# Weight sums moved to later blocks, and a recurrence kept in the state over its decay

**Trace summary.** One profiled execution on the slowest core, in us unless ns is written; L12 is line 12 of the kernel. 1 busy time (PEld: TensorE's weight loads), 2 busy tenths in 40 slices (PEclk: granted clock), 3 DMA queues, 4 the chain that ended last, 5 costly groups with the idle time before them and its releaser, 6 DMA issues.

```text
span 2538.1 us, 32871 instructions; the slowest of 8 cores (2522.1 to 2538.1 us)
## 1 busy us (share of the span) xinstructions
PE 2406.7 (95%) x11340; PEld 1438.4 (57%) x11504; DVE 1554.2 (61%) x2039; ACT 718.8 (28%) x1004; POOL 0.2 (0%) x4
## 2 busy tenths in 40 slices
PE   8999998999998999999998999999997889999996
PEld 6887777787873444444443444444444555555652
DVE  6666676656503456665554666545555678888886
ACT  4444444443412132232321232222121112211111
POOL 0000000000000000000000000000000000000000
PEclk9999999999999999999999999999998999999998
DMA  5888888999977777777899786777767975556650
GB/s 183 239 265 254 260 261 247 274 255 259 274 250 235 220 204 219 204 211 217 224 257 314 205 243 200 227 216 229 205 173 264 306 275 214 206 215 219 219 199 33
DMA packets 383300, 582.19 MB, mean 229 GB/s; under 512 B 17312, under 2 KB 271776, under 8 KB 368032
## 3 DMA queue, kind: packets, MB, share of 16 engines
q1 hardware_dynamic: 383136, 580.09, 76.0%
HBM read 355.62 MB, written 224.40 MB: 229 GB/s over the span
## 4 chain that ended last, share of the span: by engine, by line
PE 56%; DVE 15%; DMA 11%; SPq 8%; issue 5%; ACT 5%; DVEq 0%; ACTq 0%
PE pb L179 56%; SPq L197 8%; DVE CO L200 3%; DVE W L200 3%; DVE W L827 3%; DMA xcs<-CO 2%; DVE TS L200 2%; ACT CO L194 2%; DMA GRAW<-w_l 2%; DMA GRAW<-w_v 1%; DVE Z L200 1%; DMA wcs<-CO 1%; ACT GHL L194 1%; DVE GHL L200 1%; DMA GNC<-xfs 1%
## 5 line engine op out<-in xcount | busy, mean ns | idle before, releaser
L179 PE MATMUL pb<-XC,WC 128*128 128x512 bf16 x5267 | 1161.6, 380 | 24.9 <-DMA WC<-wcs 18.8
L179 PEld LDWEIGHTS pb<-XC,WC 128*128 128x128 bf16 x5376 | 526.7, 98 | 656.2 <-issue 28.3
L179 PE MATMUL pb<-WO,GHL 128*128 128x512 bf16 x1488 | 357.7, 381 | 20.2 <-DVE GHL L200 12.5
L179 PE MATMUL pb<-XH,WH 128*128 128x512 f32 x1024 | 282.6, 398 | 35.1 <-ACT WH L194 23.7
L179 PE MATMUL pb<-XL,WH 128*128 128x512 f32 x1024 | 279.2, 395 | 0.0
L179 PE MATMUL pb<-XH,WL 128*128 128x512 f32 x1024 | 276.9, 393 | 0.0
L179 PEld LDWEIGHTS pb<-WO,GHL 128*128 128x128 bf16 x1536 | 149.4, 99 | 168.1 <-issue 27.9
L179 PEld LDWEIGHTS pb<-XH,WH 128*128 128x128 f32 x1024 | 195.6, 192 | 80.6 <-issue 40.3
L179 PEld LDWEIGHTS pb<-XL,WH 128*128 128x128 f32 x1024 | 196.1, 191 | 41.4
L179 PEld LDWEIGHTS pb<-XH,WL 128*128 128x128 f32 x1024 | 194.9, 190 | 41.2
L194 ACT ACT_TABLE_LOAD x67 | 86.0, 1283 | 411.5 <-DVE GPS L524 383.8
(11 more groups left out here) (105 smaller groups left out, 1947.3 us busy)
## 6 DMA issues: line engine op xcount, KB each, us to landing
WC<-wcs SPq DMA_DIRECT2D x224, 512.0 KB, 7.2
wcs<-CO SPq DMA_DIRECT2D x224, 256.0 KB, 6.6
xcs<-CO SPq DMA_DIRECT2D x56, 512.0 KB, 5.2
XC<-xcs SPq DMA_DIRECT2D x28, 1024.0 KB, 16.5
xfs<-XF SPq DMA_DIRECT2D x16, 1024.0 KB, 6.9
GRAW<-w_l SPq DMA_DIRECT2D x32, 512.0 KB, 8.9
GRAW<-w_v SPq DMA_DIRECT2D x32, 512.0 KB, 8.6
zs<-ZOUT SPq DMA_DIRECT2D x16, 1024.0 KB, 14.5
```

The source lines that it names most:

```text
L179: return q.do("tensor", lambda e: e.matmul(out, lhsT, rhs, start=start, stop=stop), waits, inc)
```

**Old kernel.**

- median of 3 runs: 2542.9 us (2537.4 to 2568.53)
- profiled execution: 2539.63 us, span of its slowest core 2538.1 us
- TensorE busy: 2406.7 us (95%)
- VectorE busy: 1554.2 us (61%)
- ScalarE busy: 718.8 us (28%)
- DMA: 383300 packets, 582.19 MB; 271776 packets under 2 KB
- mean granted clock of the cores: 0.980 to 0.986

**Reference program.**

```python
# x: (8, 2048, 1024); D_INNER = 2048
def attn(x, omega, Win, Wl, bl, Wv, bv, Wout):
    xz = einsum('btd,ed->bte', x, Win)
    xi, z = split(xz, 2, axis=-1)
    lam = exp(-8 * softplus(omega) * sigmoid(einsum('bti,ji->btj', xi, Wl) + bl))
    v = einsum('bti,ji->btj', xi, Wv) + bv
    def step(h_prev, (x_t, v_t, lam_t)):
        vh = sum(v_t * h_prev); vv = sum(v_t * v_t)
        Qh = h_prev - 2.0 * v_t * (vh / vv)
        return lam_t * Qh + (1.0 - lam_t) * x_t
    h = scan(step, xi[:, 0], the other steps)
    return einsum('bti,di->btd', silu(z) * h, Wout)
x = layernorm(x + attn(x, ...))
x = layernorm(x + ffn(x))      # ffn: x rounded to 8 bits, ternary weights, bias
```

**Change tried.** The weight sums get a new table of places: three fewer in the xi blocks (up to 16), three more in the z blocks, of which eight now have two. The sums are stored and loaded in 2 KB runs, z in whole rows; three of the seven xi sums are loaded a quad later. The scan runs on the state divided by the decay since the chunk's start, so that its factor is a mask; per chunk A, K, M and Z (with silu(z) times the decay, G) are loaded, where K, A, W, N, S and Z were. A has two buffers. The low part of block 0 enters the output product after block 1. The last quad's stores come in chunks 1 and 2.

```diff
-    WAT = {p: 2 if 16 < p < 26 and p % 2 else 1 for p in range(3, 30)}
-    BUFS = [0 if n < 14 else n % 2 for n in range(32)]
+    WAT = {p: 1 for p in (3, 5, 6, 7, 9, 10, 11, 13, 14, 15, 16, 17, 19, 23, 27, 29)}
+    WAT.update({p: 2 for p in (18, 20, 21, 22, 24, 25, 26, 28)})
+    BUFS = [0 if n < 12 else 1 - n % 2 for n in range(32)]
...
-    d_wc = dram("wcs", [2, 8, 7, 128, 2, D], BF16)
-    d_z = dram("zs", [NCH, 128, NIC, L], F32)
+    d_wc = dram("wcs", [2, 8, 7, 2, 128, 2 * TB], BF16)
+    d_z = dram("zs", [NIC, 128, T], F32)
...
-            t_zst[ec - NIC] = dma(d_z[:, :, ec - NIC, :].rearrange("c p t -> p c t"),
-                                  ZOUT[:, :].rearrange("p (c t) -> p c t", c=NCH), "sz", w)
+            t_zst[ec - NIC] = dma(d_z[ec - NIC], ZOUT[:, :], "sz", w)
...
-            t = dma(d_wc[kind, jc, m][:, :, half * TB:(half + 1) * TB],
-                    out.rearrange("p (a t) -> p a t", a=2), sem, ws)
+            t = dma(d_wc[kind, jc, m, half], out, sem, ws)
...
-    for m in range(1, 7):
+    for m in range(1, 4):
         for part in range(2):
             load_xc(0, m, part)
...
+            if qi == 0 and m < 3:
+                load_xc(0, m + 4, 0)
+                load_xc(0, m + 4, 1)
...
     def values(qi, p):
...
+        t_g = tt(c3(gls), c3(gls), ge[:, :, 1:LA], AL.mult, (t_ge, t_gz[p]))
...
-        t_w0 = tt(WST[p][:, :], l0, starts(gv), AL.mult, (t_l0,))
-        t_w = tt(gv[:, :], gls[:, :], gv[:, :], AL.mult, (t_z, t_w0, t_a))
-        t_w = dve(lambda e: e.tensor_copy(starts(gv), WST[p][:, :]), (t_w,))
...
     def gram(c):
         ps = pb[7]
+        a = A[c % 2]
         for ic in range(NIC):
-            pe(ps[:, 0:LA], K[:, ic * L:(ic + 1) * L], A[:, ic * LA:(ic + 1) * LA], ic == 0, False,
+            pe(ps[:, 0:LA] if c else ps[:, 1:LA], K[:, ic * L:(ic + 1) * L],
+               a[:, ic * LA + (0 if c else 1):(ic + 1) * LA], ic == 0, ic == NIC - 1 and not c,
                (t_ld["K", c], t_ld["A", c], t_state, t_xt.get(c - 1), t_use.get(("e", c - 1)))
...
     def scan(c):
-        t_e = t_use["e", c] = tt(v3(W), v3(W), g, AL.mult, (t_gam[c], t_ld["W", c]))
-        if c:
-            l0 = L0[:, :].rearrange("p (i c) -> p i c", c=NCH)[:, :, c]
-            t_s = tt(ST1[:, :], l0, STATE, AL.mult, (t_state, t_l0))
-        t_e = t_use["N", c] = tt(W[:, :], W[:, :], NCT[:, :], AL.add, (t_e, t_ld["N", c]))
-        if c:
-            t_e = tt(v3(W)[:, :, 0], v3(W)[:, :, 0], ST1[:, :], AL.subtract, (t_e, t_s))
+        t_e = t_use["e", c] = tt(au, au, g, AL.mult, (t_gam[c], t_ld["A", c], t_use["A", c]))
+        t_e = t_use["M", c] = tt(au, au, v3(M), AL.add, (t_e, t_ld["M", c]))
         t_use["S", c] = dve(lambda e: e.tensor_tensor_scan(
-            W[:, :], LS[:, :], W[:, :], 0.0, AL.mult, AL.subtract), (t_e, t_ld["S", c]))
-        t_state = dve(lambda e: e.tensor_copy(STATE, v3(W)[:, :, L - 1]),
-                      (t_use["S", c], t_use["A", c]))
+            a[:, :], MASK[:, :], a[:, :], 0.0, AL.mult, AL.add), (t_e, t_state, t_mask))
...
-            if c + 1 < NCH:
-                load_c("W", c + 1, (t_use["Z", c],))
+            if c + 2 < NCH:
+                load_c("A", c + 2, (t_use["Z", c],))
...
     def mm_out(c, ic):
+        parts = [(ic, 0, 0), (ic, 0, D)] + ([(0, N, 0)] if ic == 1 else []) + ([(ic, N, 0)] if ic else [])
...
-                t_state = dve(lambda e: e.memset(STATE, 0.0), (t_xcmm[0],))
...
-        jobs += pieces(vals[p], 4) + [lambda p=p: put_values(NQ - 1, p)]
+        jobs += pieces(vals[p], 3)
...
+        if c == 1:
+            put("gkm", 0, NQ - 1)
+            put("gk", 1, NQ - 1)
...
+        if c == 2:
+            put("a", 0, NQ - 1)
+            put("ma", 1, NQ - 1)
```

More of the change, by code:

```diff
@@ L84, in build @@
+    d_g = dram("gs", [NCH, 128, NIC, L], F32)
     d_wos = dram("wos", [NIC, 128, 2 * D], BF16)
     d_wfs = dram("wfs", [NDC, 128, D], BF16)
-    pat = np.zeros((128, H), np.float32)
-    pat[:, ::L] = 1.0
     c_id = nc.inline_tensor(np.eye(128, dtype=np.float32), "c_ident")
     c_sl2 = nc.inline_tensor(np.tril(np.full((128, 128), -2.0, np.float32), -1), "c_sl2")
-    c_pat = nc.inline_tensor(pat, "c_pat")
     def at(name, shape, dt, kb):
         return nc.alloc_sbuf_tensor_at(name, shape, dt, offset=BASE + int(kb * KB))
-    QS = [at("QS%d" % h, [128, H], F32, 196.25 + 4 * h) for h in range(2)]
@@ L98, in build @@
[L98 to L112, removed]
+    LA = L + 1
+    QS = [at("QS%d" % h, [128, H], F32, 196.5 + 4 * h) for h in range(2)]
+    PL = at("PL", [128, NIC * NCH], F32, 204.5)
+    IDE = at("IDE", [128, 128], F32, 205.5)
+    IDB = at("IDB", [128, 128], BF16, 206)
+    CSL2 = at("CSL2", [128, 128], F32, 206.25)
@@ new lines, in build @@
+    COLS = at("COLS", [128, 3 * NIC], F32, 206.75)
+    WOM2 = at("WOM2", [128, NIC], F32, 207)
+    WOMN = at("WOMN", [128, NIC], F32, 207.0625)
+    ONE = at("ONE", [128, 1], F32, 207.25)
+    SCL = at("SCL", [128, 1], F32, 207.28125)
+    RSC = at("RSC", [128, 1], F32, 207.3125)
+    VVD = at("VVD", [128, 1], F32, 207.34375)
+    DVN = at("DVN", [128, 1], F32, 207.375)
+    DVP = at("DVP", [128, 1], F32, 207.40625)
+    STT = [at("STT%d" % i, [128, 16], F32, 207.4375 + 0.0625 * i) for i in range(2)]
@@ L130, in build @@
     CO = at("CO", [128, 8 * D], BF16, 136.25)
-    GRAW = [at("GRAW%d" % i, [128, 4, TB], F32, kb) for i, kb in enumerate((196.25, 188.25))]
-    XC_KB = [128, 0, 64, 16, 80, 32, 96]
+    GRAW = [at("GRAW%d" % i, [128, 4, TB], F32, kb) for i, kb in enumerate((196.5, 188.5))]
+    XC_KB = [128.0625, 0, 64, 16, 80, 32, 96]
     XC = [at("XC%d" % m, [128, NDC * 2 * TB], BF16, XC_KB[m]) for m in range(7)]
     RING = 6
-    WC_KB = [144.25, 148.25, 188.25, 152.25, 156.25, 160.25]
+    WC_KB = [144.25, 148.25, 188.5, 152.25, 156.25, 160.25]
     WC = [at("WC%d" % i, [128, 2 * D], BF16, WC_KB[i]) for i in range(RING)]
-    G2KB = [[112, 116, 120, 124, 164.25, 56],
-            [168.25, 172.25, 176.25, 180.25, 184.25, 60]]
-    GT = [[at("G%s%d" % (n, p), [128, H], F32, G2KB[p][i])
+    G2KB = [[112, 116, 120.03125, 124.0625, 164.25, 56],
+            [168.25, 172.25, 176.28125, 180.3125, 184.3125, 60]]
+    GT = [[at("G%s%d" % (n, p), [128, 8 * LA if n in ("GE", "RE") else H], F32, G2KB[p][i])
            for i, n in enumerate(("LS", "GE", "RE", "NC", "PS", "V"))]
           for p in range(2)]
-    WST = [at("WST%d" % p, [128, 8], F32, 207.3125 + 0.03125 * p) for p in range(2)]
-    PAT = at("PAT", [128, H], F32, 52)
-    ORAW = at("ORAW", [128, D], F32, 192.25)
+    PAT = at("PAT", [128, 8 * LA], BF16, 52)
+    ORAW = at("ORAW", [128, D], F32, 192.5)
     OOUT = at("OOUT", [128, 2 * D], BF16, 48)
     WO = [at("WO%d" % i, [128, 2 * D], BF16, (16, 80, 32, 96)[i // 4] + 4 * (i % 4)) for i in range(NIC)]
[L151 to L158, removed]
+    WFF = [at("WFF%d" % i, [128, 2 * D], BF16, kb) for i, kb in enumerate((112, 116, 124.0625, 168.25))]
+    K = at("K", [128, NIC * L], F32, 128.0625)
+    A = [at("A%d" % i, [128, NIC * LA], F32, kb) for i, kb in enumerate((136.0625, 64))]
+    M = at("M", [128, NIC * L], F32, 0)
+    Z = at("Z", [128, NIC * L], F32, 8)
+    MASK = at("MASK", [128, NIC * LA], BF16, 72.0625)
     GHL = [at("GHL%d" % i, [128, 2 * NIC * L], BF16, kb) for i, kb in enumerate((152.25, 144.25))]
@@ L163, in build @@
     R1 = at("R1", [128, D], F32, 160.25)
[L164 to L169, removed]
+    XTM = [at("XTM%d" % i, [128, D], F32, 188.5 + 4 * i) for i in range(2)]
+    Y1 = [at("Y1%d" % i, [128, D], F32, kb) for i, kb in enumerate((164.25, 184.3125))]
+    OUT = [at("OUT%d" % i, [128, D], F32, kb) for i, kb in enumerate((120.03125, 176.28125))]
+    BFN = at("BFN", [128, D], F32, 172.25)
+    XNT = at("XNT", [128, D], BF16, 76.125)
+    QB = at("QB", [128, D], BF16, 52)
     UB = SCG
-    A3 = A[:, :].rearrange("p (i t) -> p i t", t=LA)
-    STATE = A3[:, :, L]
+    A3 = [a[:, :].rearrange("p (i t) -> p i t", t=LA) for a in A]
+    AU = [a[:, :, 1:LA] for a in A3]
+    STATE = [a[:, :, 0] for a in A3]
     pb = [nc.alloc_psum_tensor("pb%d" % i, [128, 512], F32) for i in range(8)]
@@ L441, in build @@
     t_dst = {}
-    t_gst = [[None] * 5 for _ in range(2)]
+    t_gst = [[None] * 4 for _ in range(2)]
     t_gfree = [None, None]
     t_qs = [None, None]
-    t_l0 = None
+    t_val = [(), ()]
+    t_gz = [None, None]
+    t_pl = None
     t_gall = [[], []]
@@ L474, in load_wc @@
             ws = (t_wcmm[g - RING],)
-        t_wc[g] = dma(WC[r][:, :], d_wc[kind, jc, m].rearrange("p a t -> p (a t)"), "wc%d" % r,
+        t_wc[g] = dma(WC[r][:, :].rearrange("p (h t) -> p h t", h=2),
+                      d_wc[kind, jc, m].rearrange("h p t -> p h t"), "wc%d" % r,
                       ws + tuple(t_wc_st[kind, jc, m]))
@@ L484, in mm_prod @@
         for ic in range(NDC):
-            wh, wl = wt[:, ic * 128:(ic + 1) * 128], wt[:, D + ic * 128:D + (ic + 1) * 128]
+            w0 = ic // 4 * D + ic % 4 * 128
```

(173 more changed lines are left out.)

24 lines of the change are left out of this document (11 added, 13 removed).

**Estimate beforehand.** TensorE was taken as the bound, busy 2406.7 of 2538.1 us. From 2542.9 us, 53 us of waits and 12 us of clock were taken off, giving 2478 us, with a range of 2445 to 2522 us.

**After the run.** The kernel now needs 2.5% less time.

The changed kernel is faster by 2.5%: ratio to the kernel before 0.9749, 95% interval 0.9723 to 0.9775. The ratio rests on two executions, 2474.89 and 2479.81 us; in two others (2544.69 and 2791.8 us) the cores of one die ran at a lower clock, and such executions are left out here and in what follows. On another chip the ratio was 0.9677 (0.9586 to 0.9768). The prediction was 2478 us.

A forecast was written before the change was run, and what follows sets the result against it.

The forecast's parts named there:

- The split weight block: Input projection: TensorE's 23.7 us of waits for WH shrink as three weight sums leave the xi blocks; about 13 us back.
- The loads of the products: Products' start and half time: 18.8 us of waits for WC shrink through longer pieces, later loads, fewer tensors; about 10 us back.
- The cleared state: First Gram product: it waits 15.0 us for the cleared state and no longer reads it; about 11 us back.
- The state in the first chunks: First chunks: 18.4 us of waits for the state shrink, as W's successor A has two buffers; about 9 us.
- The low half of block 0: Chunks: the short waits for GHL, 12.5 us, go with this half issued a block later; about 10 us.
- The clock: First products and first chunks: granted clock 0.92 against 1.00 around them; fewer stalls bring back some 12 us.
- The way to the other side: Z blocks with two sums overrun eight times by about 5 us, the clock falls, ending at about 2560 us.

**Why the prediction was right, and where its terms were off.**

The prediction was 2478 us, by 53 us of waits of TensorE and 12 us of clock; measured were 2474.89 and 2479.81 us. Bound, direction and sum held: TensorE was busy 95% before and 97% after, its waits fell by 51.2 us (113.1 to 61.9) and its busy time by 10.1 us for the same instructions. The parts of the sum were off in both directions, and that the sum fits so closely is in part luck: two terms came out about 14 us lower than forecast, three about 13 higher.

**The main cause of the gain.** The largest part is the input projection, which ends 29.8 us earlier as a mean over the cores, of 62.3 us in all: 19.3 us of it are waits for WH, the high part of a weight block, and 10.4 are busy time. There two things act together: the new places of the weight sums, and the longer pieces in which stores go out (2 KB for the weight sums and whole rows of z, where 1 KB and 512 B were). Shown on one chip, with the rest of the change in place throughout: from the old places with short pieces, the places alone brought the first product forward by 11.9 us, the pieces alone by 16.8, both by 38.8; of the whole time they won 6.4, 15.7 and 40.2 us. The next part, 24.9 us, lies in the chunks: as a mean over the cores, 14.3 us from the end of the second Gram product to that of the fourth, and 7.9 in the twelve chunks after it.

**The split weight block: 13 us forecast, 19.4 measured, and the share of the pieces was missed.** The step that put the waits for WH down to the places of the sums was half right. In a xi block that carried an x sum and a weight sum, the split stood behind both in the queues of VectorE and ScalarE. The timeline of the kernel before around such a block:

```profile
209.11 1.16 ACT L194 ACTIVATE CO<-GRAW 128x512 bf16<-128x512 f32 x2 [8.21 <-DMA GRAW<-w_l]
...
218.42 2.35 DVE L200 TENSOR_TENSOR TS<-XF,XF 128x1024 f32<-128x1024 f32 x2
...
235.90 0.69 DVE L252 TENSOR_SCALAR WMSK<-WRAW 128x1024 int32<-128x1024 int32 x1
...
238.06 1.08 ACT L194 ACTIVATE WH<-WMSK 128x1024 fp32r<-128x1024 f32 x1
...
239.28 2.05 PE L179 MATMUL pb<-XH,WH 128*128 128x512 f32 x4 [5.20 <-ACT WH L194]
```

The weight sum begins at 209.11, 8.21 us late for its load, the x sum at 218.42; the mask for the split comes at 235.90, WH at 238.06, and TensorE has waited 5.20 us. With the new places these waits are gone in every core (11.3 us up to the start of the first z block before, 0 after, as a mean). But with the new places and short pieces they came back in the z blocks: 21.6 us there, against 2.6 us with long ones. The prediction had reckoned the pieces only for the loads of the products, not for the blocks that the sums were moved into. Those blocks had no DMA time left: on one core, share 1.02 at 259 GB/s with short pieces, 0.94 at 286 GB/s with long ones, and ScalarE waited 78.1 us there for places from which to store the sums with short pieces, 46.5 with long ones. The Trainium skill, page "DMA: Bandwidth & Descriptors", section "Why small descriptors are slow (HBM only)", says that each descriptor brings a fixed cost beside its bytes, so that short runs move less. By that the trace agrees in direction: 259 GB/s at a share of 1.02 against 286 at 0.94; it does not show the size of that cost. Long pieces of the weight sums and whole rows of z were parted only once, on another chip: with 1 KB weight sums and z in rows the first product came at 727.1 us, between the 716.6 with both long and the 743.6 with both short.

**The loads of the products: about 10 us forecast, 1 measured.** The step that gave 10 of 18.8 us to shorter stores and later x sums failed. The start of the products no longer waits 9.5 us for the weight sum WC, but 5.8 us for the x sums XC; the waits at half time stayed (9.3 us before, 12.0 with one of 4.85 us a little later). Why they stayed is open.

**The cleared state: 11 us forecast of 15.0, about 6 measured.** That the first Gram product no longer waits for the clearing is right. But the clearing was late because VectorE was still at the running products of the last decay quad, and the next thing that TensorE needs from VectorE, the scaled Gram matrix, stands behind the same work: the wait of 15.0 us became one of 7.5 and one of 1.4.

**The state in the first chunks: 9 us forecast, 13.4 measured.** The waits fell from 18.4 to 5.0 us, and on the slowest core it took 85.3 us before and 69.0 after from the end of the second Gram product to that of the fourth (84.5 and 70.2 as a mean over the cores). The reason given, that W had one buffer and could only be loaded after the gating while its successor A has two, was incomplete: what made W late was the DMA queue, where ten stores and five loads went ahead of it. With only the stores and three of the loads put behind W's load, in the kernel before, the load was issued at once instead of 16 us late, and VectorE's wait for W of 12.62 us was gone. The kernel got no faster by it (ratio 1.0022), as its first norm waits for all ten stores (19.60 us). The changed kernel lets that norm wait without the stores; that it needs A's second buffer is not shown.

**The low half of block 0: 10 us forecast.** The waits for it, 12.5 us in all, are gone, and twelve chunks in steady state (from the end of the fourth Gram product to that of the sixteenth) took 393.9 us instead of 401.9. The row of the kernel before with the wait, and that of the changed kernel in the same place:

```profile
2321.25 1.89 PE L179 MATMUL pb<-WO,GHL 128*128 128x512 bf16 x7 [0.89 <-DVE GHL L200]
```

```profile
2266.30 2.75 PE L174 MATMUL pb<-WO,GHL 128*128 128x512 bf16 x11
```

Eleven products run through where the last seven had waited 0.89 us. That it is the order of the products alone was not tried by itself; the fewer small operations of VectorE in each chunk fall in the same 8.0 us.

**The clock: 12 us forecast, 10.1 measured on the slowest cores, but at another place.** The prediction read this loss from the first products and the first chunks, where the clock was 0.92. As a mean over the cores TensorE's busy time fell by 14.4 us, and most of that in the input projection (712.0 to 701.5 us), 0.2 in the products and 3.8 in the chunks. On one core the granted clock over the xi blocks was 0.96 with old places and short pieces, 0.98 with old places and long pieces, 1.00 with the new places, where TensorE had no idle time; between its two levels of 1.2 and 2.4 GHz it was lowered in the windows that hold waits. The mean over the cores and the whole span went from 0.981 to 0.992.

**The way to the other side**, z blocks with two sums that overrun, was real: with the new places alone in the kernel before, waits for WH in the z blocks were 23.3 us, up to 10.1 at a time, and the one execution took 2562.71 us, the kernel before 2559.8 to 2574.03 there. With long pieces as well these waits were 2.6 us, on another chip: the pieces are why it did not come.

**What to carry to other kernels.**

Work moved out of a stage that overruns must be priced in the stage that takes it in, with all its costs: here the sums fitted the engines of the z blocks but not their DMA time until the pieces were longer. A wait that ends on one engine is worth only what is left before the next thing that the same engine delivers late. Where a load is late, read the queue that it stands in before giving it a second buffer, and then look at what else waits for the stores that are put behind it.

**What the runs showed of the hardware.**

The same input projection ended at 744.3 us on one chip and at 756.4 on another (mean over the cores; kernel before, and the kernel before with only the last stores moved), where waits for WH were 29.1 us instead of 20.8. An issue can hold the DMA queue for long: that of the load of Z, in 512 B pieces, took 17.36 us, and the next transfer was issued right behind it, at 1990.98 us.
